# A selective-scan and expert block on one core: dt and u spread by way of DRAM in one packet a row, TensorE fillers in the first sequence, another order of the last projections and sums

**Trace summary.** The page is one execution under the profiler, slowest core; times in us unless marked ns, Lnnn a source line. Parts: engine busy times, 40 slices in busy tenths (PEclk is TensorE's granted clock), DMA queues, the critical chain, the costliest instruction groups (busy, mean ns, idle before and its releaser), DMA issues.

```text
span 197.1 us, 2601 instructions
## 1 busy us (share of the span) xinstructions
PE 167.6 (85%) x656; PEld 68.9 (35%) x656; DVE 160.9 (82%) x291; ACT 122.6 (62%) x228; POOL 152.8 (78%) x114
## 2 busy tenths in 40 slices
PE   7898778969559999989978998699886869999972
PEld 5552534323122444322324443223222224433331
DVE  2478879799379899999698699999984999985353
ACT  3779895958438777788947596887363220697010
POOL 1021499899956959999979999999899976868910
PEclk9999999999979999999999999999999796999999
DMA  5978899958998899949997999599979999200101
GB/s 130 271 271 193 228 227 316 268 166 215 271 332 200 214 288 290 279 87 259 258 268 140 318 298 288 175 236 280 261 171 276 320 329 329 73 0 2 53 0 53
DMA packets 20334, 42.54 MB, mean 216 GB/s; under 512 B 2352, under 2 KB 5056, under 8 KB 20192
## 3 DMA queue, kind: packets, MB, share of 16 engines
q1 hardware_dynamic: 20320, 42.38, 78.8%
HBM read 24.48 MB, written 1.38 MB: 131 GB/s over the span
## 4 chain that ended last, share of the span: by engine, by line
PE 22%; DMA 18%; DVE 18%; issue 9%; SPq 8%; POOL 7%; DVEq 1%; ACT 0%; POOLq 0%
DMA gates<-g_rows 9%; PE f_ps L1111 9%; DMA g_bc<-gates 9%; DVE hs L417 6%; DVE xg L428 5%; SPq L228 3%; PE y_ps L1141 3%; DVE db L399 3%; PE s_ps L1120 2%; POOL hc L894 2%; PE s_ps L1080 2%; SPq L264 1%; POOL db L894 1%; POOL uv L894 1%; POOL dtv L894 1%
## 5 line engine op out<-in xcount | busy, mean ns | idle before, releaser
L1111 PE MATMUL f_ps<-xg,wr 128*128 128x512 f32 x128 | 66.4, 649 | 18.7 <-DVE xg L428 18.7
L894 POOL TENSOR_TENSOR hc<-hs,c_row 128x1024 f32<-128x1024 f32 (+1 forms) x32 | 74.5, 2327 | 4.2 <-DVE hs L417 4.2
L417 DVE TENSOR_TENSOR_SCAN hs<-da_ps,db 128x512 f32<-128x512 f32 x64 | 74.6, 1206 | 3.1 <-ACT da_ps L584 3.0
L584 ACT ACTIVATE da_ps<-dt_sp,a_neg 128x512 f32<-128x512 f32 x64 | 42.4, 681 | 22.2 <-DVE hs L417 21.9
L428 DVE TENSOR_TENSOR xg<-g_bc,xn_ps 128x1024 f32<-128x1024 f32 x32 | 38.2, 1200 | 12.2 <-DMA g_bc<-gates 12.2
L894 POOL TENSOR_TENSOR db<-u_sp,b_row 128x512 f32<-128x512 f32 x31 | 39.4, 1272 | 11.2 <-DMA u_sp<-uv 10.9
L1111 PEld LDWEIGHTS f_ps<-xg,wr 128*128 128x128 f32 x128 | 23.9, 201 | 58.9 <-DVE xg L428 35.5
L399 DVE TENSOR_TENSOR db<-u_sp,b_ps 128x512 f32<-128x512 f32 x31 | 21.0, 677 | 0.0
L1120 PE MATMUL s_ps<-hs,cst 128*32 128x512 f32 x128 | 17.9, 604 | 0.0
L1141 PE MATMUL y_ps<-hc,cst 128*32 128x512 f32 x124 | 15.3, 595 | 0.0
L584 ACT ACTIVATE gr<-y_ps,gve 128x1 f32<-128x1 f32 x4 | 1.0, 261 | 18.6 <-PE y_ps L1172 18.6
(11 more groups left out here) (174 smaller groups left out, 238.1 us busy)
## 6 DMA issues: line engine op xcount, KB each, us to landing
g_bc<-gates SPq DMA_DIRECT2D x32, 512.0 KB, 7.0
dt_sp<-dtv SPq DMA_DIRECT2D x32, 256.0 KB, 7.7
u_sp<-uv SPq DMA_DIRECT2D x31, 256.0 KB, 8.0
c_row<-bc SPq DMA_DIRECT2D x6, 256.0 KB, 4.7
x_tok<-in_x SPq DMA_DIRECT2D x4, 256.0 KB, 7.5
wr<-in_w_r SPq DMA_DIRECT2D x1, 1024.0 KB, 8.9
x_ch<-in_xT SPq DMA_DIRECT2D x4, 256.0 KB, 9.5
b_row<-bc SPq DMA_DIRECT2D x3, 256.0 KB, 3.9
```

Of the source, the lines that this page charges most:

```text
L417: inc(dve.tensor_tensor_scan(hs[:, P % RING, k, :], da_ps[:, k * L:(k + 1) * L], db[:, P % DBR, k, :], 0.0, ALU.mult, ALU.add), "scan_done")
L584: act.activation(dst, src, func, **kw).then_inc(S[name], 1)
L894: pool.tensor_tensor(dst, a, b, op).then_inc(S[name], 1)
L1111: mm = pe.matmul(f_ps[:, :], wr[:, e, :], xg[:, G % XG, k, :], start=False, stop=(e == E - 1))
```

**Starting point.**

| what | value |
|---|---|
| time, median of 2 runs | 198.86 us (196.26 to 201.45) |
| profiled execution: time, span | 198.88 us, 197.1 us |
| VectorE, GpSimd, ScalarE busy | 160.9 us (82%), 152.8 us (78%), 122.6 us (62%) |
| TensorE matmul busy, mean granted clock | 167.6 us (85%), 0.972 |
| DMA packets, bytes, mean rate | 20334, 42.54 MB, 216 GB/s |
| dt spread, u spread, gates spread: median from issue to landing | 7.7, 8.0, 7.0 us |
| gates to DRAM: median from issue to landing | 9.2 us |

**Computes.**

```python
xn = layernorm(x)                       # x: 4 sequences x 512 steps x 128 channels
h = layer_norm(xn) * ln_g + ln_b
x, z, dt_raw, res, Bm, Cm, sg = split(h @ in_proj_w.T)
xc = silu(causal_conv4(x) + conv_b);  dt = softplus(dt_raw)
for t in steps:                         # state: 128 channels x 16
    hstate = exp(dt[t] * A) * hstate + dt[t] * Bm[t] * xc[t]
    y[t] = sum(hstate * Cm[t], -1)
    s[t] = mean(hstate * sigmoid(sg[t]), channels)
y = group_norm(y + xc * D) * silu(z)
s_out = concat([y, s]) @ out_proj_w.T + res + xn
g = silu(xn + sum(top2_gate[e] * (xn @ Wr[e].T + br[e])) + mean(shared experts))
out = x + s_out * g
```

**Modification.** dt and u of most pairs go to DRAM side by side (one write of each per sequence), and one DMA a pair brings both back, 4 KB a row, into one tile; the first four pairs, and the first two pairs of each later sequence, are still spread straight from SBUF. In pair 4 the next gates are now issued ahead of the rows of B and C, and these ahead of the first dt and u of the next sequence. TensorE gets 5 filler matmuls at each of two places in pair 0 of the first sequence, and 8 in place of 6 before it; two ScalarE operations of the first sequence move from pair 1 to pair 3. In the last sequence the z projection comes at pair 1 in place of 4, the output projection of the sequence before is put ahead of a state sum, and behind the last pair the sums for y come first, with the residual, z and s products of the output projection between the steps of the group norm; the fillers there go.

```diff
@@ -157,8 +157,8 @@
         half_t = o3[:, 0:D]
 
 
-        dt_sp = sb("dt_sp", [128, RING, L])
-        u_sp = sb("u_sp", [128, RING, L])
+        du_sp = sb("du_sp", [128, RING, 2, L])
+        dt_sp, u_sp = du_sp[:, :, 0, :], du_sp[:, :, 1, :]
         db = sb("db", [128, DBR, 2, L])
...
@@ -202,6 +202,18 @@
 
         def hcols(n):
             return slice(n % KEEP * XP + KW - 1, (n % KEEP + 1) * XP)
+
+        def direct(P):
+
+            return P < RING or P % NP < 2
+
+        def wait_spread(eng, P, part):
+
+            in_slot = [Q for Q in range(P % RING, P + 1, RING) if direct(Q) == direct(P)]
+            if direct(P):
+                eng.wait_ge(S[f"{part}_in{P % RING}"], 16 * (len(in_slot) - (part == "u" and in_slot[0] == 0)))
+            else:
+                eng.wait_ge(S[f"du_in{P % RING}"], 16 * len(in_slot))
 
         block = ctx.enter_context(nc.Block())
...
@@ -220,26 +232,40 @@
             eng.dma_start(wr[:, :, :], w_r).then_inc(S["wr_in"], 16)
             eng.dma_start(br[:, :], b_r).then_inc(S["br_in"], 16)
 
-            def spread(dst, src, P, name):
-
-                n, p = divmod(P, NP)
-                w, j = divmod(p, NQ)
-                rows = src[32 * j + w:32 * j + 32:2, slot(n)].unsqueeze(1)
-                eng.dma_start(dst[:, P % RING, :], rows.to_broadcast([PC, PS, L])).then_inc(
-                    S[f"{name}_in{P % RING}"], 16)
+            def channels(src, P):
+
+                w, j = divmod(P % NP, NQ)
+                return src[32 * j + w:32 * j + 32:2, :]
+
+            def slot_free(P):
+                if P >= RING:
+                    eng.wait_ge(S["da_rdy"], 2 * (P - RING + 1))
+                    eng.wait_ge(S["db_first"], P - RING + 1)
+                    eng.wait_ge(S["db_second"], P - RING + 1)
 
             def spread_dt(P):
                 eng.wait_ge(S["dtv_rdy"], P // NP + 1)
-                if P >= RING:
-                    eng.wait_ge(S["da_rdy"], 2 * (P - RING + 1))
-                spread(dt_sp, dtv, P, "dt")
+                slot_free(P)
+                rows = channels(dtv[:, slot(P // NP)], P).unsqueeze(1).to_broadcast([PC, PS, L])
+                eng.dma_start(dt_sp[:, P % RING, :], rows).then_inc(S[f"dt_in{P % RING}"], 16)
 
             def spread_u(P):
                 eng.wait_ge(S["uv_rdy"], P // NP + 1)
-                if P >= RING:
-                    eng.wait_ge(S["db_first"], P - RING + 1)
-                    eng.wait_ge(S["db_second"], P - RING + 1)
-                spread(u_sp, uv, P, "u")
+                slot_free(P)
+                rows = channels(uv[:, slot(P // NP)], P).unsqueeze(1).to_broadcast([PC, PS, L])
+                eng.dma_start(u_sp[:, P % RING, :], rows).then_inc(S[f"u_in{P % RING}"], 16)
+
+            def du_to_dram(n):
+                for k, (src, rdy) in enumerate(((dtv, "dtv_rdy"), (uv, "uv_rdy"))):
+                    eng.wait_ge(S[rdy], n + 1)
+                    eng.dma_start(du[n, :, k * L:(k + 1) * L], src[:, slot(n)]).then_inc(S["du_out"], 16)
+
+            def spread_du(P):
+                eng.wait_ge(S["du_out"], 32 * (P // NP + 1))
+                slot_free(P)
+                rows = channels(du[P // NP], P).unsqueeze(1).to_broadcast([PC, PS, 2 * L])
+                eng.dma_start(du_sp[:, P % RING, :, :].rearrange("p k t -> p (k t)"), rows).then_inc(
+                    S[f"du_in{P % RING}"], 16)
 
             def store(b):
                 eng.wait_ge(S["o3_rdy"], b + 1)
...
@@ -289,29 +315,35 @@
                 spread_dt(P)
             for P in range(1, RING):
                 spread_u(P)
+            du_to_dram(0)
             gates_to_dram(0)
-            spread_dt(RING)
-            spread_u(RING)
+            spread_du(RING)
             for G in range(GR):
                 spread_gates(G)
             for P in range(PAIRS):
                 b, p = divmod(P, NP)
-                if p == 4 and b < B - 1:
+                after = b < B - 1
+                if p == 4 and after:
                     rows_to_dram(b + 1)
-                if 0 < P < PAIRS - RING:
+                if p == 5 and after:
                     spread_dt(P + RING)
                     spread_u(P + RING)
-                if p == 4 and b < B - 1:
-                    spread_rows(b + 1)
-                if p == 6 and b < B - 1:
+                    du_to_dram(b + 1)
+                if p == 6 and after:
                     gates_to_dram(b + 1)
-                if p == 7 and b < B - 1:
+                if 0 < P < PAIRS - RING and not direct(P + RING):
+                    spread_du(P + RING)
+                if p == 7 and after:
                     for G in expert_pairs(b, 6):
                         spread_gates(G + GR)
-                if p != 6 or b == B - 1:
+                if p != 6 or not after:
                     for G in expert_pairs(b, p):
                         if G + GR < PAIRS:
                             spread_gates(G + GR)
+                if p == 4 and after:
+                    spread_rows(b + 1)
+                    spread_dt(P + RING)
+                    spread_u(P + RING)
                 if P == 3:
                     eng.dma_start(wout[:, :], w_out).then_inc(S["wout_in"], 16)
                 if p == 3 and b > 1:
...
@@ -392,7 +424,7 @@
 
             def input_product(P):
 
-                dve.wait_ge(S[f"u_in{P % RING}"], 16 * (P // RING + (P % RING > 0)))
+                wait_spread(dve, P, "u")
                 dve.wait_ge(S["b1_rdy"], P // NP) if P >= NP else dve.wait_ge(S["pe_b1"], 1)
                 if P >= DBR:
...
@@ -559,10 +591,10 @@
                 sequence(b, b > 0, b < B - 1)
 
             b = B - 1
-            s_sum(b)
             y_sum(b)
             channel_stats(b)
             channel_mean_var(b)
+            s_sum(b)
             group_mean(b)
 
             dve.wait_ge(S["gn_mean_rdy"], 1)
...
@@ -798,12 +830,8 @@
                     P = b * NP + p
                     if p == 0 and before and after:
                         ln2(n)
-                    if p == 1:
-                        if before:
-                            experts_sigmoid(b - 1)
-                        else:
-                            state_log(0)
-                            state_sigmoid(0)
+                    if p == 1 and before:
+                        experts_sigmoid(b - 1)
                     if p == 3 and after:
                         softplus_sides(n)
                     if p == 4:
@@ -812,7 +840,7 @@
                         if after:
                             state_exp(n)
                             rows_out(n)
-                    if p == 5:
+                    if p == (5 if after else 2):
                         z_out(b)
                     if p == 6 and after:
                         state_log(n)
@@ -841,12 +869,15 @@
                         conv_sigmoid(n)
                     if p == 3 and after:
                         softplus_log(n)
+                        if not before:
+                            state_log(0)
+                            state_sigmoid(0)
                     if p == 4 and before:
                         gn_apply(b - 1)
-                    if p == 5:
+                    if p == (5 if after else 2):
                         z_sigmoid(b)
-                        if not after:
-                            last_weights()
+                    if p == 5 and not after:
+                        last_weights()
                     if p == 6:
                         if after:
                             state_sigmoid(n)
...
@@ -1007,14 +1038,12 @@
                             best_gates(n)
                         if before:
                             y_gate(b - 1)
-                    if p == 6:
+                    if p == (6 if after else 3):
                         z_silu(b)
-                    if p == 7:
-                        if before:
-                            times_g(b - 1)
-                        if not after:
-                            plus_x(b - 1)
-                            f_silu(b)
+                    if p == (7 if after else 6) and before:
+                        times_g(b - 1)
+                    if p == 7 and not after:
+                        plus_x(b - 1)
                     if P < PAIRS - 1:
                         outputs(P)
 
@@ -1038,6 +1067,7 @@
             P = PAIRS - 1
             pool.wait_ge(S["scan_done"], 2 * P + 1)
             tt("last_hc_pool", hc[:, P % HCR, 0, :], hs[:, P % RING, 0, :], c_row[:, b % 2, 0, :], ALU.mult)
+            f_silu(b)
             pool.wait_ge(S["gf_rdy"], b + 1)
             pool.wait_ge(S["o3_rdy"], b)
             pool.wait_ge(S["xch_in1"], 32)
...
@@ -1155,10 +1185,10 @@
 
             def last_sum():
 
-                for k, name in ((1, "last_hc_dve"), (0, "last_hc_pool")):
+                for k, name in ((0, "last_hc_pool"), (1, "last_hc_dve")):
                     pe.wait_ge(S[name], 1)
```

(59 more changed lines are left out.)

**Effect.** Run time went up by 2.3%.

The changed kernel took 206.89 us (median of 11, 201.34 to 208.95) against 199.63 us before (median of 10, 196.26 to 202.22). The ratio is 1.0226, 95% interval [1.0123, 1.0329]: slower, where faster was forecast. Most executions of the changed kernel, and the profiled one at 211.25 us, lay above 205 us, and since every ratio here compares only the faster executions of each kernel, this one rests on the two near 201.5 us alone and is the cautious figure; by the medians it is 206.89 / 199.63 = 1.036.

A forecast was written before the change was run, and what follows sets the result against it. The prediction had three engines share the limit, with the DMA queue setting the end only in some stretches. From 198.9 us it took 3.5 (queue), 2.5 (end) and 0 (fillers), giving 192.9, said as 192.5 us, between 187.5 and 198.

The forecast's parts named there:

- the way to the other side: Every sequence: queue stands still until dt and u writes land, next u and gates 3 us later, about 201 us; slower: 0.10.
- 3 to 4 us gained: Transfer queue: earlier gates and rows plus joined dt and u shorten waits for gates and u; 3.5 us booked.
- halving the packets: Spreads of dt and u: joining them halves the packets of most pairs; part of the queue's 3 to 4 us.
- Pair 4's gates: Pair 4's queue order: gates ahead of B and C rows remove most of a 4.3 us wait and start rows earlier.
- The end of the kernel: After the last pair: products move behind the y sums; about 3 us come forward, perhaps 0.5 returns, 2.5 us net.
- The fillers: First sequence, TensorE: the filler matmuls buy nothing and may cost under 1 us; counted as 0.
- the middle is full: From 110 to 120 us VectorE and GpSimd are busy 9.90 and 9.96 of 10 us; cheaper transfers buy almost nothing there.
- the queue sets the end in some stretches: The DMA queue limits only some stretches, such as 50 to 60 us: VectorE busy 5.65 us, queue share 1.04.

**Why the prediction was wrong.**

**The main cause.** The kernel got slower because the two writes of dt and u to DRAM stand in the one transfer queue ahead of pair 5's gates, the gates' own way to DRAM and the next dt and u, and because the order ahead of them, in pair 4, was changed as well. With the new queue order, all spreads from SBUF and no such writes, the kernel took 195.5 us (0.977 of before); with the same writes put in, read by nobody, 203.9 us (1.032). With the writes of the three later sequences moved behind the gates it took 196.6 us (0.988). So it is their place, not their 2.1 MB. Yet most of the cost comes only with the new order: with the changed kernel's writes at the same place and its reads from DRAM, but the old order in pair 4, the time was 199.0 us (0.992).

How the place turns into time is shown in part. With the writes, VectorE's waits for gates rose from 8.0 to 15.0 us, GpSimd's for u from 8.4 to 18.5 us, and TensorE's matmuls, at a lower granted clock, took 173.2 us in place of 167.5. With the old order in pair 4 the first sequence's gates of pair 5 were issued as late (12.6 us behind the rows' write, against 11.8 us), but VectorE waited 13.5 us for gates, GpSimd 11.7 us for u, and TensorE's matmuls took 167.3 us. How much of the loss is waiting and how much is clock was not tried apart.

The prediction named a queue held up by the writes as the way to the other side, at 201 us, and gave slower a chance of 0.10. But it had the queue stand still until the writes have landed, and in the kernel at 203.9 us nothing waits for them before the end: it is being issued ahead of the others that costs. The sum counted the writes as a detail inside a gain.

**Step that failed first: "3 to 4 us gained" by the queue.** This whole part was a loss. With the transfers put back as before and only the rest changed, the ratio was 0.9725; with everything it was 1.0226. The difference, 5.0% or some 10 us, is what the new transfers and their order cost, where 3.5 us had been booked as a gain.

**Step that failed second: halving the packets.** The forecast took one 4 KB row as cheaper than two of 2 KB. With dt and u read from DRAM in joined rows and the writes of one sequence in place of four the kernel took 198.6 us (1.003), 2.6% above the two separate spreads from SBUF. The profile after shows it: 512 KB of dt and u from DRAM took a median of 11.1 us to land (9.5 us in the kernel with the old order in pair 4), the two 256 KB transfers 7.7 and 8.0 us before, and these overlap. By the trace's packet records, averaged over all packets of a size, a 4 KB packet took 256 ns in the changed kernel and a 2 KB packet 127 ns in the kernel before. In the kernel before, the gates' 4 KB packets already took 225 ns. The number of packets was read as cost; here their time went nearly by bytes.

**Pair 4's gates: the wait moved.** The forecast was that issuing them before the rows removes most of a wait of 4.3 us and starts the rows earlier. The wait of 4.35 us did go. But the rows were read at 48.90 us, not earlier than before (45.60): they waited 5.1 us for their write to land, and everything behind came later, so the next gates were waited for 6.28 us. With the same order and the spreads from SBUF this wait for the rows was 0.8 us at most, the rows came at 43.42 us, and the order was harmless (195.5 us). With the joined reads from DRAM and only one sequence's writes it was 4.4 us. So the new order exposes a landing that dt and u from DRAM have made long, where the old order has two spreads of dt and u in between; together with DRAM it costs about 3% (0.992 with the old order, 1.0226 with the new). The issue times follow: pair 5's gates came 9.0 us behind the rows' write before and 16.0 us behind it after.

**The end of the kernel: right sign, wrong mechanism.** 2.5 us were forecast from bringing the last y sums forward. With the queue and its transfers as before and only the engines' order and the fillers changed, the kernel gained (0.9725; 4.3 us by the medians, 5.5 by the ratio). But the sums came no earlier after the last scan: VectorE waited 5.18 us for them, and scan to end was 17.7 us against 16.9, since GpSimd reached its last product later. The gain lies ahead of that: the output projection of the sequence before was moved ahead of a state sum, VectorE's 2.9 us wait for it went, and the last scan started 3.0 us sooner after its predecessor. 3.0 - 0.8 = 2.2 us is the difference of these two profiled spans (197.1 and 194.8 us) to 0.1; the rest of the ratio is not located. That the forecast of a gain came true here is luck. The fillers were not tried alone; in that kernel the first sequence took 40.8 us from first scan to first scan, 40.4 before, so they moved nothing that shows.

**What was right.** That the middle is full and that the queue sets the end in some stretches held. The conclusion drawn from it did not: where one in-order queue sets the end, an added transfer can delay all that stands behind it, as the 195.5 us without the writes and the 203.9 us with them show.

A page of the Trainium skill, "DMA: Bandwidth & Descriptors", section "Two DMAs through the same engine are not ordered", says that a DMA that reads what an earlier one wrote needs a wait on the earlier one's semaphore before it is issued. The trace has those waits: SyncE waited 5.0 us in four waits for the writes of dt and u, and 10.4 us in three for the rows; what happens without them no run here shows.

**What to carry to other kernels.**

Before a round trip through DRAM is put into a queue that issues in order, list what stands behind the write and who waits for it: writes that nobody reads cost some 8 us in one place and 1 to 2 in another. Count a merged transfer by its bytes and by when its last byte lands, not by packets. When an early wait is taken out by an exchange of order, look for what the old order hid: here the spreads of dt and u stood between the rows' write and the wait for its landing. And look at TensorE's clock when a wait grows: what is lost may be more than the wait.

**What was not expected of the hardware.**

Issuing a transfer is not a fixed cost: a write of dt or u took SyncE 0.43 to 0.58 us at pair 7, where in the first sequence only two transfers had been issued in the 2 us before, and 0.74 to 1.86 us at pair 5, there right behind eight others issued one after the other. The Trainium skill ("DMA: Bandwidth & Descriptors", section "Issuing engines are not separate DMA queues") calls the time to initiate a DMA usually small relative to the DMA; here two issues took 1.29 + 1.08 us with four transfers behind them in the next 2 us, and in the changed kernel the eight issues of such writes, 1.25 to 1.73 us each, all lie on the chain that ended last, while the writes took 4.5 us (median) from issue to landing.

TensorE's clock was lower where the writes stood in the way. The kernel with the new order, spreads from SBUF and the writes, from 100 to 120 us (columns as in the profile by stretch: TensorE matmul, weight load, VectorE, ScalarE, GpSimd, clock, DMA share, GB/s):

```profile
100.00:110.00 10.00, 6.80 (x22) 2.67 (x21) 7.32 (x8) 3.46 (x7) 9.82 (x7) 0.77 0.90 220
110.00:120.00 10.00, 10.00 (x36) 4.34 (x37) 8.56 (x12) 6.01 (x10) 10.00 (x8) 0.71 1.03 305
```

The granted clock was 0.77 and 0.71, part of the time at 1.2 in place of 2.4 GHz; without the writes it was 1.00 in both stretches. TensorE had been busy for 6.80 us of 10 in the first, and was busy without a gap in the second. The chain that ended last runs there, from 106.18 to 126.44 us, through TensorE alone, and has the same groups of matmuls at both levels of the clock (start us, us, what):

```profile
106.18 3.78 PE f_ps L1137 x4
...
111.48 3.57 PE y_ps L1167 x16
...
121.52 1.72 PE f_ps L1137 x4
...
134.39 1.72 PE y_ps L1167 x16
```

These two groups alone took 3.9 us longer, and the scans from that at 100.33 to that at 127.05 us took 26.7 us, where they took 21.8 us without the writes (97.94 to 119.69). So some of the cost of the writes was paid as clock: as an estimate up to 5.7 us, the difference of the matmul times, of 8.9 us between the two spans (193.0 and 201.9). All four executions with the writes had a mean granted clock of 0.930 to 0.958, all four without them 0.962 to 0.973. A low clock is not bound to that place of the writes, though: in the profiled execution with the writes later, at 200.30 us, it was 0.67 from 100 to 110 us. What the kernel would take with the writes and a full clock was not measured.
